# A decoder layer on eight cores: input by tiles, masks, the end of the scan and residual picks in another order

### What does this kernel compute?

```python
x = x + mamba2(layernorm(x))           # in_proj, causal conv of 4, silu, SSD scan
                                       # (64 heads of 16, state 128, chunks of 64),
                                       # y*silu(gate), RMS norm, out_proj
x = x + experts(layernorm(x), fside, ctx)
    # two SmoothQuant int8 linears per sequence: s = sqrt(amax_x/amax_w);
    # quantize x/s and w*s by row to +-127; gate_up, silu(gate)*up, down
x = x + moe(layernorm(x))              # router softmax, top-p 0.9 mask,
                                       # 8 experts: (silu(x@g)*(x@u))@d, weighted
```

### What does the change do?

- `x` comes as four loads of 256 KB, one for each tile of 128 tokens, each contiguous in memory, on SyncE's queue, with a semaphore each; the small parameters follow on the same queue instead of ScalarE's. VectorE takes statistics and roots of tiles 0 and 1, then of 2 and 3, and normalizes in pairs.
- The three copies of the far masks stand before `far_block(0)`, the four block masks behind it; `mask(0)` waits for both, TensorE for the copies alone.
- ScalarE does `gate_silu(6)` ahead of `squared(4)`.
- Turns 7 and 8 and the end of the scan: `first_low(0)` and `hidden_low(6)` move from turn 7 to turn 8, `first_low(1)` behind the root of the sums of squares, `largest_w(1)` behind the last sum of squares, `largest_w(0)` behind the root of three tiles. On TensorE the products of slice 6 for tiles 0 and 1 move behind the sums over channels and join those of slice 7.
- The residual picks for the last stage (`acc` from `xc`): the first multiply and the first of the two multiply-adds move from the second quantized linear to waits of the first.

The diff, without the renumbering of semaphores:

```diff
--- before.py
+++ after.py
@@ -407,9 +407,9 @@
 
         @block.sync
         def _(sp):
-            for half in range(2):
-                t = slice(2 * half, 2 * half + 2)
-                sp.dma_start(xc[:, t], x[:, t]).then_inc(ld_x[half], 16)
+            for tt in range(TT):
+                sp.dma_start(xc[:, tt], x[tt]).then_inc(ld_x[tt], 16)
+            sp.dma_start(small[:], params).then_inc(ld_small, 16)
             for g in range(len(GROUPS)):
                 win_in(sp, g)
 
...
@@ -464,7 +464,7 @@
                     cums_in(2)
                 if i == 3:
                     sp.wait_ge(subd, 6)
-                    sp.dma_start(xc, x).then_inc(ld_res, 16)
+                    sp.dma_start(xc, x.rearrange("t p d -> p t d")).then_inc(ld_res, 16)
                 if 1 <= n < NX - 1:
                     wout_in(n + 1)
                 if i == 6:
...
@@ -621,7 +621,6 @@
 
         @block.scalar
         def _(act):
-            act.dma_start(small[:], params).then_inc(ld_small, 16)
             own = Chain(own_a, act)
 
             def win_split(g):
...
@@ -652,7 +651,8 @@
 
             act.wait_ge(s_const, 2)
             nc.scalar.activation(spare[:], ident[:, 0:1], ACT.Exp)
-            root(slice(0, TT), 1)
+            root(slice(0, 2), 1)
+            root(slice(2, 4), 2)
             win_split(0)
             for tt in range(TT):
                 act.wait_ge(t1, tt + 1)
...
@@ -743,9 +743,11 @@
             clip = clipped(0)
             for i in TURN:
                 n, c, y = i + 1, i + 2, i - 1
+                if i == 6:
+                    gate_silu(i)
                 if 2 <= i < 7:
                     squared(i - 2)
-                if 0 <= i < NX:
+                if 0 <= i < NX and i != 6:
                     gate_silu(i)
                 if 2 <= i < 7:
                     hidden(i - 2)
...
@@ -772,13 +774,13 @@
                     weight_high(1)
 
             nc.scalar.activation(spare[:], ones, ACT.Ln)
-            root(slice(0, TT), 2)
+            root(slice(0, TT), 3)
             weight_high(2)
             weight_high(3)
-            root(slice(0, TT - 1), 3)
+            root(slice(0, TT - 1), 4)
             weight_high(4)
             weight_high(5)
-            root(slice(TT - 1, TT), 4)
+            root(slice(TT - 1, TT), 5)
             weight_high(6)
             weight_high(7)
 
...
@@ -888,19 +890,26 @@
                 nc.vector.tensor_tensor(win_l[:, :, c0:c0 + n], raw_win[g], win_h[:, :, c0:c0 + n],
                                         ALU.subtract).then_inc(win_low[g], 1)
 
+            def pair(a):
+                for tt in (a, a + 1):
+                    ins = nc.vector.bn_aggr(mv[:, tt, :], st6[:, tt, :])
+                link(ins)
+                root_of(mv[:, a:a + 2, 1], slice(a, a + 2))
+
+            def pair_normalized(a, k):
+                refined(rn, slice(a, a + 2), k)
+                for tt in (a, a + 1):
+                    nc.vector.tensor_scalar(xc[:, tt, :], xc[:, tt, :], mv[:, tt, 0:1], rn[:, tt:tt + 1],
+                                            ALU.subtract, ALU.mult).then_inc(xz, 1)
+
             for tt in range(TT):
-                if tt % 2 == 0:
-                    dve.wait_ge(ld_x[tt // 2], 16)
+                dve.wait_ge(ld_x[tt], 16)
                 ins = nc.vector.bn_stats(st6[:, tt, :], xc[:, tt, :])
-            link(ins)
-            for tt in range(TT):
-                ins = nc.vector.bn_aggr(mv[:, tt, :], st6[:, tt, :])
-            link(ins)
-            root_of(mv[:, :, 1], slice(0, TT))
-            refined(rn, slice(0, TT), 1)
-            for tt in range(TT):
-                nc.vector.tensor_scalar(xc[:, tt, :], xc[:, tt, :], mv[:, tt, 0:1], rn[:, tt:tt + 1],
-                                        ALU.subtract, ALU.mult).then_inc(xz, 1)
+                if tt % 2:
+                    link(ins)
+                    pair(tt - 1)
+            pair_normalized(0, 1)
+            pair_normalized(2, 2)
             win_split(0)
             for tt in range(TT):
                 dve.wait_ge(t1h, tt + 1)
...
@@ -945,16 +954,21 @@
                 dve.wait_ge(gp, 1)
                 dve.wait_ge(s_const, CONSTS)
                 g = ps[:, 7, :].rearrange("p (x t) -> p x t", x=TT)
-                for j in range(NB):
-                    r = slice(j * BL, (j + 1) * BL)
-                    nc.vector.tensor_tensor(gm32[r], g[r, :, r], tri[r].unsqueeze(1).to_broadcast([BL, TT, BL]), ALU.mult)
                 nc.vector.tensor_copy(gl[0:CHUNK, :, 0:CHUNK], g[0:CHUNK, :, CHUNK:])
                 nc.vector.tensor_copy(gl[CHUNK:FAR, :, FAR:], g[CHUNK:FAR, :, FAR:])
                 nc.vector.tensor_copy(gl[FAR:, :, CHUNK:FAR], g[0:BL, :, BL:CHUNK]).then_inc(gmr, 1)
 
+            def block_masks():
+                g = ps[:, 7, :].rearrange("p (x t) -> p x t", x=TT)
+                for j in range(NB):
+                    r = slice(j * BL, (j + 1) * BL)
+                    ins = nc.vector.tensor_tensor(gm32[r], g[r, :, r], tri[r].unsqueeze(1).to_broadcast([BL, TT, BL]),
+                                                  ALU.mult)
+                ins.then_inc(gmr, 1)
+
             def mask(n):
                 if n == 0:
-                    dve.wait_ge(gmr, 1)
+                    dve.wait_ge(gmr, 2)
                 dve.wait_ge(ed, n + 1)
                 for half in range(2):
                     v = eb[n % 3][:, half * 512:(half + 1) * 512].rearrange("p (x h t) -> p x h t", x=2, h=QH)
...
@@ -1003,6 +1017,8 @@
                 if y >= 0:
                     dve.wait_ge(fsd, y + 1)
                     spread_u = own.mark(nc.vector.tensor_tensor(e[:, 0:E64], e[:, 0:E64], ps[:, 6, tail], ALU.mult))
+                if i == 8:
+                    first_low(0)
                 if 0 <= n < NX:
 
                     dve.wait_ge(xt, n + 1)
...
@@ -1041,12 +1057,14 @@
                         dve.wait_ge(lod, y - 1)
                     nc.vector.scalar_tensor_tensor(out=h, in0=xall[y % 3], scalar=dcol[:, y:y + 1], in1=ps[:, 7, :],
                                                    op0=ALU.mult, op1=ALU.add).then_inc(yrd, 1)
+                if n == 0:
+                    mix_masks()
                 if 0 <= n < NX:
                     far_block(n)
                 if i == 0:
                     win_split(3)
                 if n == 0:
-                    mix_masks()
+                    block_masks()
                 if 2 <= c < NX:
                     conv(c + 2)
                 if i == 0:
...
@@ -1074,22 +1092,21 @@
                     own.wait(added_o)
                     dve.wait_ge(gsd, y + 1)
                     nc.vector.tensor_tensor(h, h, gs[:, y % 3], ALU.mult).then_inc(yd, 1)
+                if i == 6:
+                    hidden_low(y)
                 if i == 8:
-                    largest_w(1)
-                if i >= 6:
+                    hidden_low(y - 1)
                     hidden_low(y)
-                if i == 7:
-                    first_low(0)
-                    first_low(1)
 
             dve.wait_ge(sqa, NX)
             dve.wait_ge(sqd, NX)
             nc.vector.tensor_tensor(ssum, ssum, sqb, ALU.add).then_inc(sqa, 1)
+            largest_w(1)
             rows_inverse(1)
             dve.wait_ge(ssq, 1)
             root_of(ps[:, 7, 0:TT], slice(0, TT), 1.0 / DIN)
-            largest_w(0)
-            refined(rs, slice(0, TT), 2)
+            first_low(1)
+            refined(rs, slice(0, TT), 3)
 
             def residual(tt):
                 dve.wait_ge(op, tt + 1)
...
@@ -1123,15 +1140,16 @@
             link(residual(2))
             link(spread_of(2))
             root_of_tiles(0, TT - 1)
+            largest_w(0)
             rows_inverse(0)
-            refined(rn, slice(0, TT - 1), 3)
+            refined(rn, slice(0, TT - 1), 4)
             for t in range(TT - 1):
                 normalized(t)
             link(residual(TT - 1))
             link(spread_of(TT - 1))
             root_of_tiles(TT - 1, TT)
             largest_z(0)
-            refined(rn, slice(TT - 1, TT), 4)
+            refined(rn, slice(TT - 1, TT), 5)
             normalized(TT - 1)
             for t in range(1, TT):
                 largest_z(t)
...
@@ -1151,6 +1169,8 @@
                                                op0=ALU.max, op1=ALU.mult).then_inc(smooth_in, 1)
                 if lin:
                     half_picked = own.mark(nc.vector.tensor_scalar(avs, av[:, 0:TH], which[:, 0:1], None, ALU.mult))
+                else:
+                    halves = own.mark(nc.vector.tensor_scalar(acc, xc[:, 0:TH], which[:, 0:1], None, ALU.mult))
                 dve.wait_ge(smooth_out, lin + 1)
                 link(nc.vector.reciprocal(sr[:, 0:n], sq0[:, 0:n]))
                 link(nc.vector.tensor_tensor(sr[:, 0:n], sr[:, 0:n], ra[:, 0:n], ALU.mult))
...
@@ -1159,6 +1179,13 @@
                 dve.wait_ge(sbr, 2 * lin + 1)
```

(32 more changed lines are left out.)

### What does the profiler show before the change?

One profiled execution on the slowest core, in us unless ns is written; L12 is line 12 of the kernel. 1 busy time (PEld: TensorE's weight loads), 2 busy tenths in 40 slices (PEclk: granted clock), 3 DMA queues, 4 the chain that ended last, 5 costly groups with the idle time before them and its releaser, 6 DMA issues.

```text
span 464.2 us, 9324 instructions; the slowest of 8 cores (458.6 to 464.2 us)
## 1 busy us (share of the span) xinstructions
PE 413.8 (89%) x3248; PEld 290.5 (63%) x3248; DVE 322.5 (69%) x498; ACT 245.2 (53%) x333; POOL 86.6 (19%) x88
## 2 busy tenths in 40 slices
PE   0698989999979366679999999999999999999997
PEld 0555656666734243439867848768678588587683
DVE  2779989999786798864775874856838838658041
ACT  1678877779532356534754564635626635446120
POOL 5446554565210060136000000000000000000000
PEclk9999999999997889579999999999999999999999
DMA  7966678664994050107875583783764847831001
GB/s 190 342 157 152 156 178 188 175 158 115 256 289 175 0 152 31 47 7 214 276 225 187 181 251 119 259 269 115 229 213 143 265 138 223 263 122 74 1 0 47
DMA packets 22894, 76.42 MB, mean 165 GB/s; under 512 B 3904, under 2 KB 4032, under 8 KB 21440
## 3 DMA queue, kind: packets, MB, share of 16 engines
q1 hardware_dynamic: 22704, 75.71, 55.1%
q10 hardware_dynamic: 144, 0.12, 0.2%
HBM read 70.50 MB, written 1.11 MB: 154 GB/s over the span
## 4 chain that ended last, share of the span: by engine, by line
PE 67%; DVE 15%; issue 6%; DMA 5%; ACT 5%; SPq 2%; DVEq 0%; ACTq 0%
PE ps L1344 20%; PE ps L1346 20%; PE ps L1345 20%; DMA spread_c<-in_upT 2%; DMA spread_c<-in_x 2%; PE ps L1498 2%; SPq L483 1%; DMA room<-decays 1%; DVE cacc L915 1%; PE ps L1486 1%; DVE win L888 1%; PE ps L1463 1%; PE ps L1587 1%; DVE wsc L1174 1%; DVE win L967 1%
## 5 line engine op out<-in xcount | busy, mean ns | idle before, releaser
L1344 PE MATMUL ps<-bT,win 128*128 128x256 bf16 x256 | 70.2, 274 | 0.5 <-DVE cT L1272 0.5
L1345 PE MATMUL ps<-cT,win 128*128 128x256 bf16 x256 | 70.2, 274 | 0.0
L1346 PE MATMUL ps<-bT,win 128*128 128x256 bf16 x256 | 70.1, 274 | 0.0
L1344 PE MATMUL ps<-bT,worka 128*128 128x256 bf16 x256 | 69.8, 273 | 0.0
L1346 PE MATMUL ps<-bT,workb 128*128 128x256 bf16 x256 | 69.8, 273 | 0.0
L1345 PE MATMUL ps<-cT,worka 128*128 128x256 bf16 x256 | 69.8, 273 | 0.0
L1324 DVE TENSOR_TENSOR gs<-cacc,ps 128x512 f32<-128x512 f32 x32 | 21.8, 681 | 56.9 <-ACT cacc L848 56.7
L848 ACT ACTIVATE cacc<-ps 128x512 f32<-128x512 f32 x32 | 18.8, 589 | 64.1 <-PE ps L1346 64.1
L840 ACT ACTIVATE xn<-gs 128x512 bf16<-128x512 f32 x32 | 20.1, 630 | 59.0 <-DVE gs L1324 57.1
L1327 DVE TENSOR_TENSOR spread_c<-gs,xn 128x512 bf16<-128x512 f32 x32 | 22.5, 703 | 26.8 <-ACT xn L840 26.8
L1307 DVE TENSOR_TENSOR workb<-room,worka 128x1024 bf16<-128x1024 f32 x32 | 37.4, 1221 | 2.8 <-ACT worka L645 2.8
(11 more groups left out here) (276 smaller groups left out, 932.6 us busy)
## 6 DMA issues: line engine op xcount, KB each, us to landing
room<-in_downT SPq DMA_DIRECT2D x32, 512.0 KB, 4.7
room<-in_gateT SPq DMA_DIRECT2D x31, 512.0 KB, 5.0
room<-in_upT SPq DMA_DIRECT2D x31, 512.0 KB, 5.1
room<-in_winT SPq DMA_DIRECT2D x4, 1024.0 KB, 15.8
spread_c<-cums SPq DMA_DIRECT2D x16, 256.0 KB, 6.2
et<-spread SPq DMA_DIRECT2D x8, 448.0 KB, 5.8
room<-decays SPq DMA_DIRECT2D x48, 64.0 KB, 3.3
wst<-in_woutT SPq DMA_DIRECT2D x8, 256.0 KB, 8.9
```

What stands on the lines that cost most here:

```text
L1344: nc.tensor.matmul(dst, wh, mh, start=first, stop=False)
L1345: nc.tensor.matmul(dst, wh, ml, start=False, stop=False)
L1346: return nc.tensor.matmul(dst, wl, mh, start=False, stop=last)
```

### What were the times without the change?

| what | value |
|---|---|
| time, median of 3 (lowest, highest) | 489.97 us (463.74, 492.57) |
| the profiled execution's own time | 465.75 us |
| its span, slowest core (all cores) | 464.2 us (458.6 to 464.2) |
| busy share | TensorE 89%, VectorE 69%, ScalarE 53%, GpSimd 19% |
| chain that ended last, by engine | PE 67%, DVE 15%, issue 6%, DMA 5%, ACT 5% |
| granted TensorE clock, by stretch | 1.00 in 112 to 135 us, 0.80 in 135 to 152, 0.77 in 152 to 167, 1.00 in 167 to 185, 0.66 in 185 to 208 |
| VectorE before the second transposes of the scan, 45.95 us | idle 0.35 us |
| VectorE, reduction of `awr` at 135.95 us | 1.21 us |
| TensorE, end of the scan | idle from about 134.6 to 137.97 us |
| VectorE, three tiles: variance ready, root refined from | 149.40 us, 150.27 us |

### Faster or slower?

Run time stayed within half a per cent, down by 0.49%.

The changed kernel takes 462.99 us (median of 12, lowest 461.94), the kernel before 466.04 us in 12 executions of the same comparison. The ratio is 0.9951, with a 95% interval from 0.9936 to 0.9966: 2.3 us faster, where 6.5 us were forecast. The profiled execution took 463.8 us, its slowest core 462.2 us.

What follows compares the result with a forecast made beforehand. Ahead of the experts, VectorE's order and short waits were taken to set the pace, though TensorE is busy 89%. Gains 1.8 + 0.4 + 3.6 + 0.7 = 6.5 us, from about 464.5 to 458.0 us; 8 in 10 between 454.0 and 462.0.

Steps and rivals of the forecast that it cites:

- input by tiles: Start: three tiles' statistics hide under the arriving loads, 0.65 us left behind the last; 1.8 us gained.
- mask order: Block masks of the scan: VectorE keeps the same work, only its wait for the next transposes goes; 0.4 us gained.
- end of the scan: Last slice to residuals: last sum of squares 4 us earlier, last tile's residual 3.6 us earlier.
- picks: Second quantized linear: two picks leave, gaining 0.8 us; they cost 0.1 us in the first linear's waits; 0.7 us net.
- 0.35 us wait: Masks: VectorE's wait for the next transposes, the only part of its time there that can go; 0.4 us.
- the reduction of 1.21 us: End of the scan: reduction of awr, leaves the last sum of squares' path with one subtraction; sum 4 us earlier.
- the reduction of 2.29 us: Ahead of the residuals: moves behind the root of three tiles, fills a 0.9 us wait and costs the rest.
- the second pick: Second quantized linear: 0.74 us pick right ahead of a link of the chain; both picks' leaving gains 0.8 us.

### Why was the prediction wrong?

**Main cause.** 6.5 us were forecast and 2.3 measured, because the gains of four parts (input by tiles 1.8, mask order 0.4, end of the scan 3.6, picks 0.7) were added as if each lasted to the end. That sum is the step that failed. Followed through the profiles (means over the cores), the changed kernel is 2.2 us early at VectorE's second slice (45.3 to 43.1 us), where start and masks should give 2.2 us. One slice later 0.3 us of it is left (57.3 to 57.0 us), and at the last slice too. The end of the scan adds 2.9 us of the 3.6 forecast, and the picks add nothing. That makes 3.2 us for the mean core.

What takes the start is a meeting of two engines that the prediction did not look for. GpSimd's scaling of the second slice takes 3.10 us instead of 1.05, since a weight subtraction of VectorE now begins 0.13 us ahead of it and not 0.35 us behind, and TensorE waits 2.5 us for the result. That the mask order makes the two change places is shown from both sides. The mask order alone, put into the kernel before, gave the 3.10 us on all cores and a slower kernel (ratio 1.0019, from 1.0002 to 1.0037). The old order, put back into the changed kernel, gave 1.05 us again and the next slice at 55.7 us, 1.3 us earlier.

That the early start would have reached the end without the meeting is not shown, and most of the times speak against it. With the new input alone GpSimd's scaling keeps its 1.05 us, and that kernel gained 0.7 us (ratio 0.9986, from 0.9965 to 1.0007; the mean core 0.5 us), though its profiled execution was still 2.2 us early at the experts. The old mask order put back gave a ratio of 0.9928 and GpSimd's scaling moved ahead gave 0.9936, against 0.9951. That is about 1 us, with overlapping intervals (the mean core gained 0.7 and 1.3 us on the changed kernel). So the meeting may account for about half of the 1.9 us lost there, and where the rest goes stays open.

**The start: right in size, wrong in what it is worth.** The forecast was 1.8 us, for statistics hidden under the loads, and 2.1 us came (20.0 to 17.9 us where dt, the step size of the scan, is read). The first tile landed at 3.7 us and not at 8.7, and only the last tile's statistics (0.69 us) stood behind the last load.

**The masks: the right gain, and the wrong sign.** VectorE was to gain its 0.35 us wait, and gained 0.55 us (from its first product of the first slice to that of the second it takes 5.91 us instead of 6.46). The prediction looked only at what waits for the masks, not at who runs beside VectorE 5 us later. The half microsecond cost 2.05 us on GpSimd, and the mask order alone made the kernel 0.9 us slower where 0.4 us faster was forecast.

**The end of the scan: the right path, two terms off.** The last sum of squares was forecast 4 us earlier, for one weight subtraction and the reduction of 1.21 us that leave its path. These two, read from the rows, make only 2.9 us. It did come 3.8 us earlier, counted from slice 7 (25.4 to 21.6 us in the mean): 1.0 us of it from a term that the prediction did not have. The two subtractions had taken 3.43 us because they stood 0.05 us behind a product of GpSimd, and apart from it each takes 1.22 us. Behind the sum of squares the prediction had the reduction of 2.29 us fill a wait of 0.9 us. From the variance of three tiles to their refined root it is 2.88 us now and was 0.87 us, so it costs 2.0 us there. From the last sum of squares to the last residual six cores take 14.4 us, with a granted clock of 1.00 where it was 0.77 to 0.99 before. Cores 4 and 0 take 17.8 and 16.1 us, with a clock of 0.81 and 0.89, and they are the two slowest of the execution. So of the 3.6 us forecast for the last residual 2.9 arise in this stretch. With this part alone in the kernel before, the mean of four cores took 2.6 us less.

**The picks: no gain.** The prediction took the second pick (0.74 us) for a link in the chain, because the next instruction follows it without a gap. Without it VectorE is idle there: the next one waits 0.68 us more, until ScalarE's scaling is there. From the smoothing input `ra` to that instruction it is 10.22 us before and 10.23 after (10.21 to 10.24 on every core), and from `ra` to the experts' input 21.5 us in both. In the first linear the picks cost nothing either: from its `ra` to that of the second linear it is 25.8 us before and 25.7 after.

**The slowest core.** The prediction carried the gain over to the slowest core in full. The mean core gained 3.2 us (461.5 to 458.3) and the slowest one 2.6 us (463.9 to 461.2; means over timed executions of two comparisons, 25 of the kernel before and 11 of the changed one). In the profiled execution the slowest two were those whose clock fell both behind TensorE's wait for GpSimd and in the output projection.

**A second taker behind the first, partly open.** With the meeting avoided by letting GpSimd scale first, VectorE came to the third slice at 55.1 us instead of 57.0, and the next turn gave it back: 13.0 us instead of 10.7, with TensorE waiting 1.2 to 2.4 us for the copies of the masked blocks. With most of two groups of sums, 1 MB each, left out of the loads ahead of them, the turn took 11.1 us on four cores. But such turns vary from core to core in kernels where nothing of the kind was changed (10.7 to 12.1 us in the kernel before, 16.3 us on one core of the kernel with the new end of the scan alone), so how much of the early start can be kept at all stays open. The best kernel tried had a ratio of 0.9928.

### What carries over to other kernels?

When engines run in step and the load of one is moved by half a microsecond, look at which instructions of VectorE and GpSimd come to lie beside each other in the next turns, and give a short result that TensorE waits for a clear lead. Gains at different places do not add: follow each to the next wait that everything must pass, here GpSimd's scaling and then the copies through one queue, before it is put into a sum. An instruction that stands without a gap ahead of the next may still be filling a wait, so ask what else the next one needs.

### What was not expected of the hardware?

A GpSimd product of 96x512 takes 1.05 us alone and 3.10 us when it starts 0.13 us behind a VectorE subtraction of 2.3 us with two inputs in SBUF, the cores' on-chip memory. It works the other way too: the subtraction takes 2.8 us instead of 2.3 when the product was first by 0.35 us, and two subtractions took 3.43 us instead of 2 times 1.22 when a product of 1.26 us was first by 0.05 us. Waits of TensorE of nearly the same length, 2.47 to 2.64 us, at nearly the same moment, were followed by a lower clock on four cores and by a full one on the other four, which made turns of 14.4 to 14.8 and of 13.0 us.
